# Second products of the experts three units behind the first ones instead of two, in a two-block transformer kernel on eight cores

## The chip, the cores and the metric

The kernel runs on all 8 cores of one Trainium2 chip. Every core computes 512 of the 4096 tokens and the halo of 320 tokens ahead of them that it needs itself, so no core waits for another. The metric is the device time of the slowest core in microseconds (us). Each core has a TensorE (PE, matmuls; its weight loads are shown apart as PEld), a VectorE (DVE), a ScalarE (ACT), a GpSimd (POOL) and a SyncE (SP) that issues the DMA transfers here. Each engine works through its own instructions in the order in which they are written, and engines wait for each other on semaphores.

## What is computed

Two adaptive-layer-norm blocks. The change touches the second half of the first block, a mixture of eight experts over all tokens in the window, of which the reference says:

```python
gates = mask / (jnp.sum(mask, axis=-1, keepdims=True) + EPS)
h = jax.nn.gelu(jnp.einsum('bsd,edh->besh', x, W1) + b1[None, :, None, :], approximate=False)
out = jnp.einsum('besh,ehd->besd', h, W2) + b2[None, :, None, :]
y = jnp.einsum('bse,besd->bsd', gates, out)
```

D is 256, the hidden width H is 512, E is 8 experts, and the gates are the two largest probabilities of a softmax over the experts. Every expert is computed for every token, and the gate (often zero) multiplies its result. Before it stand four layers of linear attention with a feed-forward part, behind it a gated linear attention and a routed feed-forward part.

## The kernel before

The stage is the function `experts` (lines 1144 to 1667). Each fp32 operand is split into a high part in the fast fp32 format and a low part (what is left), and a product is three matmuls: high weight by high data, low weight by high data, high weight by low data. With 256 input channels in two chunks that makes six matmuls for one 128-row block of a product (`products`, lines 117 to 127).

The window is two tiles: A with 320 tokens (the halo) and B with 512 (the core's own). The list STEPS holds 16 steps, one expert and one tile each: n = 0 to 7 are experts 0 to 7 on A, n = 8 to 15 are experts 7 to 0 on B. Each step has HC = 4 units, the four blocks of 128 hidden channels. The units are numbered q = 4n + c. A unit is:

- F(q), the first product (`first_product`, lines 1477 to 1486): six matmuls into PSUM bank 0 or 1. It waits until unit q-2 has been read from its bank. F(4n), the first of a step, waits also for the low part of the first weight half of step n (the semaphore split_first, line 1482).
- G(q), two GELUs on ACT (lines 1359 and 1360), of which the second writes the high part h_h. They wait for F(q).
- R(q), the low part of the hidden block (`rest`, line 1218): hf minus h_h, on POOL in the steps of tile A (n under FIRST = 8) and on DVE in those of tile B.
- S(q), the second product (`second_product`, lines 1454 to 1475): four matmuls that need G(q), at lines 1470 and 1471, and two that need R(q), at line 1474. They add into a pair of banks that alternates from step to step. Its last matmul counts up the semaphore w2_mm.

The hidden blocks h_h, hf and h_l have R_HID = 4 buffers. The weights have two buffers w_h and w_l by step. Before step n+1 its weights are split during step n: the high parts on ACT (`high`, line 1294; half k = 0 holds the weights of the first product, k = 1 those of the second), the low parts (`low`, line 1224) on DVE for k = 0 in tile A, and on POOL otherwise. Steps 8 and 9 take the weights that steps 7 and 6 left, so nothing is split for them. `high(n + 1, 0)` stands on ACT right behind G(4n+1), and `high(n + 1, 1)` right behind G(4n+2); both wait until w2_mm is 4n, which is until S(4n-1), the last second product of the step before, has ended. In `low` and `high` nothing else waits for the second products.

Other work of the stage lies between the units. On PE: `turn_gates(A)` behind unit 5; `tokens(B)` (which waits until ACT has written the gates of A) ahead of F(8); `channels(B)` (which waits for DVE's normalisation of tile B) ahead of F(16); `logit_product(B)` ahead of F(24); `halo(n)` in steps 9 to 15 behind c = 1. On ACT: `gates_out(A)` behind `high(2, 0)` in step 1; `normal(B)` behind step 4; the sigmoids of `halo(11)` (lines 1331 and 1334) ahead of G(47), with a table load on each side. On DVE: `low` stands at c = 1; behind it `measure(B)` in step 2 and the normalisation of B in step 3; then `gated(n - 1)` (line 1580: reads the second products' banks and multiplies by the gates, whose tiles come back by DMA from gate_rows) at c = 2 and `add(n - 1)` at c = 3; in step 12 and 13 the scans and reciprocals of the halo (lines 1612 to 1628).

Of the kernel before, what the change touches and what calls it, by code (L numbers as in the profile page):

```python
# [46 lines left out]
HC = H0 // P  # L47
# [58 lines left out]
def wait(eng, sem, count):  # L106

    if count > 0:
        eng.wait_ge(sem, count)


def weight(buf, at, chunk, width, out):
    a = at + chunk * width + out * P
    return buf[:, a:a + P]
# [109 lines left out]
def deviation(pool, m, rstd, veps, w):  # L224

    nb = len(blocks(w))
    return pool.tensor_tensor(rstd[:, 0:nb], veps[:, 0:nb], m.minus_half[:, 0:nb], ALU.pow)  # L227
# [909 lines left out]
def experts(nc, m, io, gate_rows):  # L1137
# [7 lines left out]
    with ctx:  # L1145
# [35 lines left out]
        NSTEPS = len(STEPS)  # L1181
# [2 lines left out]
        LOAD_OF = [LOADS.index(n) if n not in HELD else 2 * E0 - 1 - n for n in range(NSTEPS)]  # L1184

        FIRST = 8
        SPLIT_FIRST = 2

        GLA_STEPS, GLA_HALO = range(E0 - 2, E0 + 2), E0 + 1
# [6 lines left out]
        def tile(n):  # L1196
            return WINDOW_TILES[STEPS[n][1]]

        def half(n):
            return n % 2 if n < E0 else (n + 1) % 2  # L1200
# [5 lines left out]
        def wait_rest(eng, q):  # L1206

            if q < FIRST * HC:
                eng.wait_ge(s["hl_first"], q + 1)
            else:  # L1210
                eng.wait_ge(s["hl_s"], q + 1 - FIRST * HC)

        def rest(eng, q):
            w, r = tile(q // HC)[1], q % R_HID
            eng.wait_ge(s["h_s"], q + 1)

            wait(eng, s["w2_mm"], q + 1 - R_HID)
            return eng.tensor_tensor(h_l[:, r, 0:w], hf[:, r, 0:w], h_h[:, r, 0:w].bitcast(F32), ALU.subtract)

        def low(eng, n, k):  # L1220

            l = LOAD_OF[n]
            eng.wait_ge(s["split_hi"], 2 * l + k + 1)
            return eng.tensor_tensor(w_l[:, half(n), HALVES[k]], raw[l % R_RAW][:, HALVES[k]], w_h[:, half(n), HALVES[k]].bitcast(F32), ALU.subtract)
# [27 lines left out]
        def _(pool):  # L1252
# [11 lines left out]

            for n in range(SPLIT_FIRST):
                low(pool, n, 1).then_inc(s["split_last"], 1)
            for n, (e, t) in enumerate(STEPS):
                if n == 3:
                    normal(B)
                if n == GLA_HALO:  # L1270
# [4 lines left out]
                    deviation(pool, m, m.rstd_a, m.veps_a, HALO).then_inc(s["halo_rs"], 1)  # L1275
                if n < FIRST:
                    for c in range(HC):
                        rest(pool, n * HC + c).then_inc(s["hl_first"], 1)
                if SPLIT_FIRST <= n + 1 < NSTEPS and n + 1 not in HELD:
                    if t == B:  # L1280
# [7 lines left out]
        def _(act):  # L1288
            def high(n, k):
                l = LOAD_OF[n]  # L1290
                act.wait_ge(m.we_in[l % R_RAW], 16 * (l // R_RAW + 1))

                wait(act, s["w2_mm"], HC * (n - 1))
                act.activation(w_h[:, half(n), HALVES[k]], raw[l % R_RAW][:, HALVES[k]], ACT.Identity).then_inc(s["split_hi"], 1)
# [50 lines left out]

            for n in range(SPLIT_FIRST):
                for k in range(2):
# [3 lines left out]
            for n, (e, t) in enumerate(STEPS):  # L1351
                w = tile(n)[1]
                for c in range(HC):
# [6 lines left out]
                    act.activation(h_h[:, q % R_HID, 0:w], ps[:, c % R_H, 0:w], ACT.Gelu, bias=b1).then_inc(s["h_s"], 1)  # L1360
                    if SPLIT_FIRST <= n + 1 < NSTEPS and n + 1 not in HELD and c in (1, 2):
                        high(n + 1, c - 1)
# [19 lines left out]
        def _(pe):  # L1382
            def tokens(t):
                a, w = WINDOW_TILES[t]
                if t == B:

                    pe.wait_ge(s["nm"], 1)
                    pe.wait_ge(s["gt_s"], 1)
                pe.wait_ge(s["x_s"], t + 1)
                to_tokens(pe, ps, 6, x[:, :, a:a + w], w, ident).then_inc(s["tr"], 1)  # L1390

            def channels(t):
                pe.wait_ge(s["nm"], t + 1)
                to_channels(pe, ps, (2, 6)[t], yn[:, t], WINDOW_TILES[t][1], ident).then_inc(s["back"], 1)

            def logit_product(t):
                a, w = WINDOW_TILES[t]

                pe.wait_ge(s["nl_s"], t + 1)
                products(pe, ps[:, (4, 6)[t], 0:w], [(wg_h[:, c * P:(c + 1) * P], wg_l[:, c * P:(c + 1) * P], n_h[:, c, a:a + w], n_l[:, c, a:a + w])  # L1400
                                                     for c in range(KC)]).then_inc(s["lg_mm"], 1)

            def turn_logits(t):
                a, w = WINDOW_TILES[t]
                pe.wait_ge(s["lg_s"], t + 1)
                for b, r in blocks(w):
                    mm = pe.transpose(ps[0:r, (5, 7)[t], b * E0:(b + 1) * E0], logits[:, a + b * P:a + b * P + r], ident[0:E0, 0:E0])
                mm.then_inc(s["turned"], 1)

            def turn_gates(t):  # L1410
                pe.wait_ge(s["gates_s"], t + 1)
                for b, r in blocks(WINDOW_TILES[t][1]):
                    mm = pe.transpose(ps[0:E0, (7, 6)[t], b * P:b * P + r], gates[0:r, t, b], ident[0:r, 0:r])
                mm.then_inc(s["gt_mm"], 1)
# [39 lines left out]
            def second_product(q):  # L1454
                n, c = divmod(q, HC)
                u, w, r = half(n), tile(n)[1], q % R_HID
                if c == 0:

                    pe.wait_ge(s["split_last"], LOAD_OF[n] + 1)
                    wait(pe, s["eb_s"], n - 1)  # L1460
                    if n == 0:

                        pe.wait_ge(s["nl_s"], 1)
                    if n == 1:

                        pe.wait_ge(s["pre_s"], 1)
                outs = [ps[:, 2 + 2 * (n % 2) + k, 0:w] for k in range(KC)]
                pe.wait_ge(s["h_s"], q + 1)
                for k in range(KC):
                    pe.matmul(outs[k], weight(w_h[:, u], WE_2, c, D, k), h_h[:, r, 0:w], start=c == 0, stop=False)  # L1470
                    pe.matmul(outs[k], weight(w_l[:, u], WE_2, c, D, k), h_h[:, r, 0:w], start=False, stop=False)
                wait_rest(pe, q)
                for k in range(KC):
                    mm = pe.matmul(outs[k], weight(w_h[:, u], WE_2, c, D, k), h_l[:, r, 0:w], start=False, stop=c == HC - 1)
                mm.then_inc(s["w2_mm"], 1)

            def first_product(q):
                n, c = divmod(q, HC)
                (a, w), u = tile(n), half(n)
                if c == 0:  # L1480

                    pe.wait_ge(s["split_first"], LOAD_OF[n] + 1)

                wait(pe, s["h_s"], q + 1 - R_H)
                products(pe, ps[:, c % R_H, 0:w], [(weight(w_h[:, u], WE_1, k, H0, c), weight(w_l[:, u], WE_1, k, H0, c), n_h[:, k, a:a + w], n_l[:, k, a:a + w])
                                                   for k in range(KC)]).then_inc(s["w1_mm"], 1)
# [7 lines left out]
            for n in range(NSTEPS):  # L1494
                if n == 2:
                    tokens(B)
                if n == 4:
                    channels(B)
                if n == 6:
                    logit_product(B)  # L1500
                for c in range(HC):
                    q = n * HC + c
                    first_product(q)
                    if q >= 2:
                        second_product(q - 2)
                    if (n, c) == (0, 0):
                        turn_logits(A)
                    if (n, c) == (1, 1):
                        turn_gates(A)
                    if (n, c) == (7, 0):  # L1510
                        turn_logits(B)
                    if (n, c) == (8, 1):
                        turn_gates(B)
                    if c == 1:
                        halo(n)
            for q in range(NSTEPS * HC - 2, NSTEPS * HC):
                second_product(q)
            keep_busy(pe, ps, 7, ident, 16)

# [1 line left out]
        def _(dve):  # L1521
# [118 lines left out]
            normal_rest(A)  # L1640
            for n in range(SPLIT_FIRST):
                low(dve, n, 0).then_inc(s["split_first"], 1)
            for n, (e, t) in enumerate(STEPS):
                for c in range(HC):
                    if n >= FIRST:
                        rest(dve, n * HC + c).then_inc(s["hl_s"], 1)
# [5 lines left out]
                    if c == 1:  # L1652
                        if t == A and n + 1 >= SPLIT_FIRST and n + 1 not in HELD:
                            low(dve, n + 1, 0).then_inc(s["split_first"], 1)
# [543 lines left out]
```

## Time and profile before

| | |
|---|---|
| median of 3 runs | 1585.85 us (1584.67 to 1586.27) |
| the profiled execution | 1585.19 us, span of its slowest core (core 7) 1583.5 us |
| spans of the cores | 1576.6 to 1583.5 us |
| busy: PE, PEld, DVE, ACT, POOL | 1417.1, 1181.0, 953.8, 909.1, 698.8 us |
| PE busy | 89% of the span |
| the stage of the experts | from about 1217 to 1407 us of core 7's span |

A row of the timeline gives the start in us from the begin of the span, the length in us, the engine, the line of the kernel, the operation, the tiles written and read, and in brackets how long the engine had been idle and what released it. Matmuls are pipelined, so a row's length is longer than the distance to the next one. `eh_h`, `eh_l` and `ehf` are h_h, h_l and hf; `we_h` and `we_l` are w_h and w_l.

### The profile page before, as it was taken

To read this page: it belongs to the slowest core of one execution; us is meant where nothing else is said; L and a number is where in the kernel's file an instruction comes from. 1 tells how busy PE (TensorE), PEld (TensorE's weight loads), DVE (VectorE), ACT (ScalarE), POOL (GpSimd) and SP (SyncE) were. 2 spreads that over 40 slices of the span, in tenths; PEclk is the share of its full clock that TensorE was granted. 3 is DMA by queue.
4 is the path that set the end of the run, shared out by engine and by line. 5 is a ranking of instruction groups with operands and counts; after the bars stand their busy time and mean duration, and the time that the engine had idled before them with its cause. 6 is when DMAs were issued, how large, how long until landed. Compare 5 with 4: busy or idle time off the path is not lost. (4 is left out here: it accounts for less than half of the span.)

```text
span 1583.5 us, 23589 instructions; the slowest of 8 cores (1576.6 to 1583.5 us)
## 1 busy us (share of the span) xinstructions
PE 1417.1 (89%) x7301; PEld 1181.0 (75%) x7301; DVE 953.8 (60%) x1758; ACT 909.1 (57%) x1485; POOL 698.8 (44%) x527
## 2 busy tenths in 40 slices
PE   5997899998987999998979999999888899987697
PEld 5776777777776777787767777777776898776575
DVE  5467787753666777745676787636642566746411
ACT  2686665665875656656865655657553676543211
POOL 2443456455424455545424555455343574325111
PEclk8799999999999999999989999999999999998899
DMA  6120000000110000000100000000300433030000
GB/s 208 49 63 3 1 1 1 1 1 1 48 34 1 1 1 1 1 0 14 51 17 1 1 1 1 1 1 25 106 30 0 141 107 107 28 120 17 1 1 14
DMA packets 15809, 47.58 MB, mean 30 GB/s; under 512 B 1204, under 2 KB 6716, under 8 KB 12872
## 3 DMA queue, kind: packets, MB, share of 16 engines
q1 hardware_dynamic: 15688, 46.07, 9.3%
q8 instruction: 63, 1.03, 0.3%
q14 instruction: 58, 0.48, 0.1%
HBM read 45.52 MB, written 0.55 MB: 29 GB/s over the span
## 5 line engine op out<-in xcount | busy, mean ns | idle before, releaser
L590 POOL TENSOR_TENSOR h_l<-hf,h_h 128x512 fp32r<-128x512 f32 (+2 forms) x232 | 277.5, 1204 | 223.0 <-ACT h_h L746 222.6
L121 PE MATMUL ps<-x_h,whi 128*128 128x512 f32 (+2 forms) x824 | 311.3, 382 | 18.3 <-ACT h_h L746 7.1
L743 ACT ACTIVATE hf<-ps,prm 128x512 f32<-128x512 f32 (+2 forms) x232 | 149.0, 642 | 303.9 <-PE ps L126 221.4
L122 PE MATMUL ps<-x_h,wlo 128*128 128x512 f32 (+2 forms) x824 | 302.0, 371 | 0.0
L126 PE MATMUL ps<-x_l,whi 128*128 128x512 f32 (+2 forms) x824 | 242.4, 376 | 27.6 <-DVE x_l L1046 21.8
L126 PEld LDWEIGHTS ps<-x_l,whi 128*128 128x128 f32 x824 | 149.2, 193 | 64.4 <-issue 39.4
L121 PEld LDWEIGHTS ps<-x_h,whi 128*128 128x128 f32 x824 | 159.0, 193 | 47.5 <-issue 22.1
L122 PEld LDWEIGHTS ps<-x_h,wlo 128*128 128x128 f32 x824 | 159.2, 193 | 23.8
L885 PE MATMUL ps<-h_h,whi 128*128 128x512 f32 (+2 forms) x464 | 171.1, 373 | 0.0
L886 PE MATMUL ps<-h_h,wlo 128*128 128x512 f32 (+2 forms) x464 | 170.1, 371 | 0.0
L1020 DVE RECIPROCAL V<-V 128x512 f32<-128x512 f32 (+2 forms) x50 | 146.1, 2921 | 5.2
L746 ACT ACTIVATE h_h<-ps,prm 128x512 fp32r<-128x512 f32 (+2 forms) x232 | 148.1, 638 | 0.0
L889 PE MATMUL ps<-h_l,whi 128*128 128x512 f32 (+2 forms) x464 | 135.8, 374 | 6.6 <-POOL h_l L590 6.4
L558 POOL TENSOR_TENSOR x_l<-xcur,x_h 128x1024 fp32r<-128x1024 f32 (+3 forms) x32 | 68.7, 2150 | 84.7 <-DVE x_h L937 84.7
L568 POOL TENSOR_TENSOR v_l<-V,v_h 128x512 fp32r<-128x512 f32 (+2 forms) x50 | 61.0, 1223 | 99.0 <-ACT v_h L689 99.0
L637 ACT ACTIVATE neg<-ps,nprm 128x512 f32<-128x512 f32 (+3 forms) x130 | 80.1, 642 | 42.9 <-PE ps L126 42.1
L889 PEld LDWEIGHTS ps<-h_l,whi 128*128 128x128 f32 x464 | 83.2, 191 | 28.0 <-issue 13.1
L885 PEld LDWEIGHTS ps<-h_h,whi 128*128 128x128 f32 x464 | 88.9, 192 | 15.6
L886 PEld LDWEIGHTS ps<-h_h,wlo 128*128 128x128 f32 x464 | 88.8, 191 | 15.4
L227 POOL TENSOR_TENSOR rstd_a<-veps_a,minus_half 128x4 f32<-128x4 f32 (+2 forms) x37 | 36.0, 972 | 111.6 <-DVE veps_a L215 95.0
L1046 DVE TENSOR_TENSOR x_l<-x,x_h 128x512 fp32r<-128x512 f32 (+2 forms) x58 | 42.9, 757 | 69.9 <-ACT x L708 69.8
L149 PE MATMUL ps<-ident 128*128 128x128 f32 x599 | 80.7, 296 | 2.0 <-DVE tot L1003 2.0
(326 smaller groups left out, 2963.2 us busy)
## 6 DMA issues: line engine op xcount, KB each, us to landing
xcur<-in_wmoe SPq DMA_DIRECT2D x9, 1024.0 KB, 5.4
stage_b<-in_wl SPq DMA_DIRECT2D x16, 320.0 KB, 3.0
wide<-in_wmoe SPq DMA_DIRECT2D x5, 1024.0 KB, 5.5
xt<-in_x SPq DMA_DIRECT2D x8, 512.0 KB, 8.8
stage_b<-in_wl SPq DMA_DIRECT2D x16, 256.0 KB, 2.7
xcur<-in_wf SPq DMA_DIRECT2D x4, 1024.0 KB, 11.1
wide<-in_wmod SPq DMA_DIRECT2D x2, 1536.0 KB, 14.6
stage_a<-in_wl SPq DMA_DIRECT2D x4, 768.0 KB, 5.3
```

The lines of the kernel that those rows point to most:

```text
L121: pe.matmul(out, wh, mh, start=start and i == 0, stop=False)
L122: pe.matmul(out, wl, mh, start=False, stop=False)
L126: mm = pe.matmul(out, wh, ml, start=False, stop=stop and i == k - 1)
L149: pe.transpose(ps[:, bank, 0:P], ident[:], ident[:])
L590: pool.tensor_tensor(h_l[:, n % R_HH, 0:w], hf[:, n % R_HF, 0:w], h_h[:, n % R_HH, 0:w].bitcast(F32), ALU.subtract).then_inc(s["h_l_s"], 1)
L637: act.activation(out[:, c, 0:w], ps[:, bank + c, 0:w], ACT.Relu, bias=vec(L, bias, c, nprm), scale=-1.0).then_inc(done, 1)
L743: act.activation(hf[:, n % R_HF, 0:w], ps[:, n % R_BANK, 0:w], ACT.Gelu_apprx_tanh, bias=vec(L, "b1", n))
L746: act.activation(h_h[:, n % R_HH, 0:w], ps[:, n % R_BANK, 0:w], ACT.Gelu_apprx_tanh, bias=vec(L, "b1", n)).then_inc(s["h_s"], 1)
L885: pe.matmul(ps[:, 2 + c, 0:w], wh, h_h[:, n % R_HH, 0:w], start=n == 0, stop=False)
L886: pe.matmul(ps[:, 2 + c, 0:w], wl, h_h[:, n % R_HH, 0:w], start=False, stop=False)
L889: mm = pe.matmul(ps[:, 2 + c, 0:w], weight(whi, W_2, n, D, c), h_l[:, n % R_HH, 0:w], start=False, stop=n == FC - 1)
L1020: dve.reciprocal(out, out).then_inc(s["rec_s"], 1)
```

## The change

The second product follows the first three units behind instead of two: S(q-3) stands behind F(q) where S(q-2) stood. Behind the last step three second products are left instead of two. Nothing else is moved: the same instructions run, and each engine other than PE has them in the same order.

```diff
         FIRST = 8
+
+        BEHIND = 3
         SPLIT_FIRST = 2
...
                     first_product(q)
-                    if q >= 2:
-                        second_product(q - 2)
+                    if q >= BEHIND:
+                        second_product(q - BEHIND)
...
-            for q in range(NSTEPS * HC - 2, NSTEPS * HC):
+            for q in range(NSTEPS * HC - BEHIND, NSTEPS * HC):
                 second_product(q)
```

## Rows read from the trace of the kernel before

**Rows 1.** The cores: span and mean granted clock of core 7.

```profile
core 7: 1583.5 us, clock 0.958
```

**Rows 2.** PE's waits, 1215 to 1410 us: total us, times, longest.

```profile
PE ps L121 <- ACT eh_h L1360: 3.1, 3, 1.8
PE ps L1474 <- DVE eh_l L1218: 2.7, 2, 2.0
PE ps L1474 <- POOL eh_l L1218: 2.5, 2, 1.9
...
PE ps L1470 <- DVE eeb L1580: 0.4, 1, 0.4
```

**Rows 3.** Busy time by stretch: PE, PEld, DVE, ACT, POOL, then clock.

```profile
1236.00:1240.00 4.00, 3.84 (x16) 3.87 (x17) 2.40 (x8) 1.80 (x5) 2.67 (x3) 0.57 0.57 238
1264.00:1267.00 3.00, 3.00 (x14) 2.96 (x13) 1.56 (x4) 0.95 (x2) 1.22 (x3) 0.50 0.03 14
1353.00:1357.00 4.00, 4.00 (x27) 3.63 (x26) 3.75 (x6) 1.51 (x2) 2.29 (x1) 1.00 0.00 0
1372.00:1377.00 5.00, 5.00 (x15) 3.95 (x16) 4.76 (x6) 1.27 (x2) 2.02 (x1) 0.66 0.00 0
```

**Rows 4.** Timeline of ACT: high(14, 0) in step 13.

```profile
1367.67 1.06 ACT L1294 ACTIVATE we_h<-wide 128x1024 fp32r<-128x1024 f32 x1 [0.93 <-PE ps L1474]
```

**Rows 5.** Timeline, step 4: high(5, 0), low(5, 0), starts of F(19) and F(20).

```profile
1271.06 1.06 ACT L1294 ACTIVATE we_h<-xcur 128x1024 fp32r<-128x1024 f32 x1
...
1272.22 1.23 DVE L1224 TENSOR_TENSOR we_l<-xcur,we_h 128x1024 fp32r<-128x1024 f32 x1 [6.55 <-ACT we_h L1294]
...
1272.55 0.31 PE L121 MATMUL ps<-n_h,we_h 128*128 128x320 f32 x1
...
1274.31 0.31 PE L121 MATMUL ps<-n_h,we_h 128*128 128x320 f32 x1
```

**Rows 6.** Timeline, steps 10 and 11: high(11, 0), low(11, 0), F(44), end of S(43), F(45).

```profile
1327.30 1.06 ACT L1294 ACTIVATE we_h<-wide 128x1024 fp32r<-128x1024 f32 x1
...
1328.50 2.39 POOL L1224 TENSOR_TENSOR we_l<-wide,we_h 128x1024 fp32r<-128x1024 f32 x1 [2.83 <-ACT we_h L1294]
...
1333.53 0.40 PE L121 MATMUL ps<-n_h,we_h 128*128 128x512 f32 x1
...
1335.86 0.62 PE L1474 MATMUL ps<-eh_l,we_h 128*128 128x512 f32 x2
1336.32 0.40 PE L121 MATMUL ps<-n_h,we_h 128*128 128x512 f32 x1
```

**Rows 7.** Timeline of PE, step 0: starts of S(0) and F(3).

```profile
1233.33 0.31 PE L1470 MATMUL ps<-eh_h,we_h 128*128 128x320 f32 x1
...
1236.16 0.47 PE L121 MATMUL ps<-n_h,we_h 128*128 128x320 f32 x1 [1.77 <-ACT eh_h L1360]
```

**Rows 8.** Timeline, steps 1 and 2: gates_out(A) on ACT, gated(0) on DVE.

```profile
1244.27 0.41 ACT L1318 ACTIVATE wide<-ps 8x320 f32<-8x320 f32 x1
...
1251.67 1.01 DVE L1580 SCALAR_TENSOR_TENSOR eeb<-ps,prm,gate_tiles 128x320 f32<-128x320 f32 x2 [5.96 <-DMA gate_tiles<-gate_rows]
```

**Rows 9.** Timeline, step 3: DVE's normalisation of B, and channels(B) on PE.

```profile
1261.73 1.90 DVE L220 TENSOR_SCALAR r_yn<-ps,mv_b,rstd_b 128x256 f32<-128x256 f32 x4
...
1265.78 1.65 PE L142 MATMUL ps<-ident,r_yn 128*128 128x128 f32 x8
```

**Rows 10.** Timeline, step 5: normal(B) begins on ACT, F(22), low(6, 0).

```profile
1274.60 0.81 ACT L1301 ACTIVATE xcur<-ps,modc 128x512 f32<-128x512 f32 x1
...
1278.40 0.38 PE L121 MATMUL ps<-n_h,we_h 128*128 128x320 f32 x1 [0.41 <-ACT eh_h L1360]
...
1280.20 1.90 DVE L1224 TENSOR_TENSOR we_l<-wide,we_h 128x1024 fp32r<-128x1024 f32 x1
```

**Rows 11.** Timeline, step 11: table load of the halo's sigmoids, and F(49).

```profile
1344.83 1.28 ACT L1331 ACT_TABLE_LOAD   x1
...
1350.38 0.48 PE L121 MATMUL ps<-n_h,we_h 128*128 128x512 f32 x1 [0.96 <-ACT eh_h L1360]
```

## The prediction

> **What bounds the kernel now.** I read the cores first: core 7 sets the time, at a clock of 0.958 [rows 1]. Then the list of waits and the timeline of all engines for the expert stage, since the change touches nothing outside it. The reader is to see how little PE waits there: between the units, 3.1 us for GELUs, 2.7 and 2.5 us for the low parts R(q) and 0.4 us for gated(0) [rows 2], 8.7 us in all out of some 175. Units run back to back otherwise, F and S together 1.76 us apart in tile A (from F(19) to F(20)) [rows 5] and 2.79 us in tile B (from F(44) to F(45)) [rows 6]. So PE sets the pace, and the most that a better order can give is those 8.7 us and what they cost in clock. The windows show the second: the granted clock is at its lower level (1.2 of 2.4 GHz) in part or all of 1236 to 1240, 1264 to 1267 and 1372 to 1377 us, behind waits of 1.8, 1.9 and 2.0 us, and stays at the upper level behind the one of 0.96 us [rows 2, 3, 11]. At half speed for about 3.4 us each, such a stretch costs 1.7 us.
>
> **What the change moves.** The matmuls are the same and every F(q) keeps its place in PE's order; each S(q) comes one F and one S later. Two things follow. R(q) and gated have 1.76 or 2.79 us more until PE needs them, so their waits go. But w2_mm counts S(4n-1) one unit later as well, and ACT's high(n+1, 0) waits for it, with G(4n+2), high(n+1, 1) and in some steps more queued behind. That this wait is real is seen where S(51) is late: high(14, 0) starts at 1367.67, released by line 1474 [rows 4].
>
> **The boundary of a step.** Take t = 0 at the start of F(4n+3). In the new order S(4n-1) stands right ahead of it. The end of a second product lies 0.16 us behind the start of the F that follows (1335.86 + 0.62 against 1336.32) [rows 6]. A hand-over between engines takes 0.10 to 0.15 us (1271.06 + 1.06 to 1272.22; 1327.30 + 1.06 to 1328.50) [rows 5, 6]. So high(n+1, 0) runs from 0.31 to 1.37. In tile A DVE's low needs 1.23 [rows 5], to 2.70, and F(4n+4) can start at 2.84 instead of 1.76: PE idles 1.1 us. In tile B low is on POOL and takes 2.39 [rows 6]: to 3.90, F(4n+4) at 4.04 instead of 2.79, idle 1.25 us. Today the same chain ends early: low(5, 0) at 1273.45 with F(20) at 1274.31, and low(11, 0) at 1330.89 with F(44) at 1333.53 [rows 5, 6]. That slack of 0.7 and 2.5 us is less than the 1.8 and 3.7 us by which the chain's start moves (from 1271.06 to 0.31 behind 1272.55, and from 1327.30 to 0.31 behind F(43), 2.80 ahead of 1333.53). There are twelve such boundaries, into steps 2 to 7 and 10 to 15.
>
> The six into tile B cost 6 x 1.25 = 7.5 us. DMAs don't enter: SP loads weights three splits ahead, and a load that is issued 2 us later has two steps left.
>
> The six into tile A differ, since other work stands between S(4n) and F(4n+4):
> - Into steps 5 and 7: 2 x 1.1 = 2.2 us. Into step 6 the logit product (six matmuls of 512, as long as half of 2.79) covers it: 0.
> - Into step 2: tokens(B), eight transposes as in channels(B), which took 1.65 us at the lower clock [rows 9], so some 0.8, covers most: 0.3.
> - Into step 3: gates_out(A), now at 1244.27 [rows 8], stands behind high(2, 0), which waits for S(3) until about 1245.7 and ends at 1246.7. So the gates' DMAs (SP's queue) start some 2.4 us later, and the tiles that land before 1251.67 now [rows 8] land near 1254.0. gated(0) ends near 1255.1, where S(8) would start at 1254.4: 0.85 us. On DVE add(0), 1.0 us, and low(3, 0) follow, to 1257.3, with F(12) free at 1256.15: 1.25 us. Together 2.1. Bounds: 1.1, the plain boundary, and 3.2, if the tiles take 1.1 us longer.
> - Into step 4: DVE's normalisation of B, 1.90 us [rows 9], stands behind low(4, 0) and so runs from 2.7 to 4.5; channels(B) waits for it until 4.6 instead of 1.76: 2.85. It then covers F(16). Bounds 1.1 and 2.85.
>
> Two blocks of ACT are reached later with less slack. In step 4 G(19) ends at 4.0 behind F(19) and normal(B) takes 4 x 0.66 us (from 1274.60 to G(20)), so G(20) ends at 7.6 and F(22), free at 6.4, waits 1.3 us instead of 0.41 [rows 10]: 0.9 more. In step 11 high(12, 1) ends 3.6 us behind F(47); from the table load to F(49) are 5.55 us [rows 11], so F(49) starts at 9.2 instead of 6.85, a wait of 2.3 us in place of 0.96.
>
> At the start F(3) waits until 1236.16 for G(1), which a table load delays; S(0) at 1233.33 fills 0.9 us of that today [rows 7], and in the new order it stands behind F(3). PE idles 0.9 us longer, and pays it back as one more S at the end: +0.9.
>
> **The sum.** Added: 7.5 + 2.2 + 0.3 + 2.1 + 2.85 + 0.9 + 2.3 + 0.9 = 19.05 us. Removed: 2.7 + 2.5 + 0.4 of rows 2 and the 0.96 that the 2.3 replaces, 6.56 us. Net +12.5 us. Clock: three lowered stretches today; in the new order I expect three again, behind the waits at F(3), channels(B) and F(49), which are the ones of over 1.8 us, and none behind R(52): 0, with 3.4 us either way as bounds. The profiled execution becomes 1585.19 + 12.5 = 1597.7; the median of the runs stands 0.66 above it, so 1598.3.
>
> **A rule against it.** low(6, 0) took 1.90 us where the usual is 1.23 [rows 5, 10], while POOL was in its R(q). The Trainium skill, in "SBUF — State Buffer", section "Who interferes with whom", says that a DVE instruction with two SBUF inputs contends with a GpSimd instruction that reads SBUF, and that whichever issued first holds the port while the other fully blocks. By that rule the length of low is a matter of what the other engine runs at that moment, and the sum would be that of the second rival; by the plain rows it stays as above.
>
> **The rivals.**
> 1. The later second products pay, and the boundary is covered: 1585.85 - 5.6 for the waits for R(q) and gated, - 3.4 for two stretches of clock = 1576.9 us, faster. It needs twelve chains to end within the slack: from the release by S(4n-1) to F(4n+4) in under 1.76 and 2.79 us. It decides at the length of high plus low; both would have to shrink, from 2.3 to 1.2 us in A. For it: the waits it removes are real [rows 2]. Against: rows 4 to 6. Chance 3%. A balance of the two within 0.2%, +-3.2 us: 2%.
> 2. DVE and POOL get in each other's way at the boundaries: where low of either engine starts behind an instruction of the other, it is 0.67 us longer (1.90 - 1.23 [rows 5, 10]), at nine uncovered boundaries 6.0 us: 1604.3. For it: DVE has gated and add right there. Against: in A, POOL's next R(q) would start at about 2.4, when low is nearly done. Chance 10%.
> 3. The clock falls behind the short stalls too. Twelve boundaries, of which eight with 1.1 to 1.25 us of idling, at 1.7 us each are 13.6 us more: 1611.9. Against: 0.96 us did nothing [rows 3, 11]; 1.25 is nearer to that than to 1.8. Chance 8%.
> 4. Half of it: a hand-over is shorter or ACT catches up, and a boundary costs 0.6 us: eight of them 4.8 us less, 1593.5. Chance 12%.
>
> **How the numbers follow.** The forecast, 1598.3, has 65%. Its own bounds: down 1.0 and 1.75 for steps 3 and 4, and 3.4 for clock, 1592.1; up 1.1 and 3.4, 1602.8. With rivals 2 and 4 the range is 1591.5 to 1605.5; outside are rivals 1 and 3 and the balance, 13%, and the edges. A measurement of this kernel can tell about 0.2%, 3.2 us, from no change. Faster by more: 3%. Within: 2%. Slower by more: 95%.
>
> **What would show it.** ACT's line 1294, which waits for line 1474 once today, should do so at all twelve boundaries; PE's line 121 should have waits released by DVE's line 1224 near 1.1 us and by POOL's near 1.25 us (none today), and line 142 one of 2.8 us behind DVE's line 220. Line 1474 should wait for nobody. F(49) should wait some 2.3 us for line 1360. If line 1294 starts as early as today, the mechanism is wrong; if its waits are there and F(4n+4) is on time, the slack was misread; if the idle is right and the time isn't, the clock did it.

## The result, and the profile after

| | before | three units behind |
|---|---|---|
| median | 1586.06 us (4 runs) | 1600.56 us (4 runs) |
| ratio to before, 95% interval | | 1.0092 (1.0068 to 1.0116) |
| spans of the cores, profiled execution | 1576.6 to 1583.5 us | 1589.3 to 1599.1 us |
| expert stage, F(0) to the end of S(63), over the cores | 172.1 to 175.0 us | 185.6 to 186.4 us |

The forecast was 1598.3 us. The change made the kernel slower by 14.5 us. The stage lengths are worked out from the timeline of each core: on the slowest core before (core 7) F(0) starts at 1230.05 and S(63) ends at 1404.84, 174.8 us; on the slowest core after (core 1) it is 186.4 us. All rows of after below are of core 1. Lines of the changed kernel are two higher than before: 1361 and 1362 are the GELUs, 1220 is `rest`, 1296 `high`, 1226 `low`, 1472 and 1476 the second product. In the kernels with the early release below, the lines behind 1296 are one or more higher again. In some executions of every kernel the cores of one die show a lower granted clock and take longer; the ratios leave such slow executions out, the medians do not.

The cores after (beside rows 1):

```profile
core 1: 1599.1 us, clock 0.970
...
core 7: 1589.3 us, clock 0.961
```

PE's waits in the stage, 1215 to 1425 us (total, times, longest), the answer to rows 2, and ACT's waits from 1229 to 1418 us:

```profile
PE ps L121 <- ACT eh_h L1362: 7.8, 5, 2.7
PE ps L121 <- POOL we_l L1226: 5.7, 5, 1.1
PE ps L142 <- DVE r_yn L220: 4.1, 2, 2.9
PE ps L121 <- DVE we_l L1226: 3.1, 3, 1.1
...
PE ps L1472 <- DVE eeb L1582: 0.6, 1, 0.6
```

```profile
ACT we_h L1296 <- PE ps L1476: 33.7, 12, 5.0
```

The low parts R(q), 5.2 us of waiting in rows 2, are gone. In their place PE waits for `low` of POOL and DVE, which it never did before, and ACT's `high` waits for a second product at all twelve boundaries. Without the 1.1 us that channels(A) waits ahead of the loop, these rows add up to 20.2 us in 15 stops (a stop is one wait of PE), against 8.7 us in 8 stops before.

An ordinary boundary in each tile, from the timeline, to be held beside rows 5 and 6: the last matmuls ahead of F(19), F(19), high(5, 0), low(5, 0), F(20), F(21); then F(43), high(11, 0), low(11, 0 and 1, merged), F(44).

```profile
1275.85 0.46 PE L1476 MATMUL ps<-eh_l,we_h 128*128 128x320 f32 x2
1276.14 0.31 PE L121 MATMUL ps<-n_h,we_h 128*128 128x320 f32 x1
1276.40 1.06 ACT L1296 ACTIVATE we_h<-xcur 128x1024 fp32r<-128x1024 f32 x1 [1.63 <-PE ps L1476]
...
1277.57 1.23 DVE L1226 TENSOR_TENSOR we_l<-xcur,we_h 128x1024 fp32r<-128x1024 f32 x1 [5.30 <-ACT we_h L1296]
...
1279.05 0.38 PE L121 MATMUL ps<-n_h,we_h 128*128 128x320 f32 x1 [0.98 <-DVE we_l L1226]
...
1280.88 0.31 PE L121 MATMUL ps<-n_h,we_h 128*128 128x320 f32 x1
...
1338.26 0.40 PE L121 MATMUL ps<-n_h,we_h 128*128 128x512 f32 x1
1338.52 1.06 ACT L1296 ACTIVATE we_h<-wide 128x1024 fp32r<-128x1024 f32 x1 [3.75 <-PE ps L1476]
...
1339.72 5.20 POOL L1226 TENSOR_TENSOR we_l<-wide,we_h 128x1024 fp32r<-128x1024 f32 x2 [6.54 <-ACT we_h L1296]
...
1342.35 0.47 PE L121 MATMUL ps<-n_h,we_h 128*128 128x512 f32 x1 [1.13 <-POOL we_l L1226]
```

The chain is the one worked out: second product, 1.06 us of high, 1.23 of low (2.4 on POOL), next step. F(19) to F(20) is 2.91 us instead of 1.76, so the boundary costs 1.15; F(43) to F(44) is 4.09 instead of 2.80, 1.3. The idle that the rows show (0.98 and 1.13) is 0.17 us less than that, as the last matmul before is modelled to last past the point where the next could start. Behind the stop F(20) to F(21) is 1.83 instead of 1.76. At these boundaries a stop thus costs some 0.24 us more than its row says.

The special steps: high(2, 0), the gates of A, gated(0), S(8) and F(12); then low(4, 0), DVE's normalisation of B and channels(B); then the sigmoids' table load and F(49).

```profile
1246.54 1.06 ACT L1296 ACTIVATE we_h<-xcur 128x1024 fp32r<-128x1024 f32 x1 [2.20 <-PE ps L1476]
1247.51 0.41 ACT L1320 ACTIVATE wide<-ps 8x320 f32<-8x320 f32 x1
...
1254.94 1.01 DVE L1582 SCALAR_TENSOR_TENSOR eeb<-ps,prm,gate_tiles 128x320 f32<-128x320 f32 x2 [6.01 <-DMA gate_tiles<-gate_rows]
...
1256.21 0.39 PE L1472 MATMUL ps<-eh_h,we_h 128*128 128x320 f32 x1 [0.62 <-DVE eeb L1582]
...
1258.46 0.39 PE L121 MATMUL ps<-n_h,we_h 128*128 128x320 f32 x1 [1.14 <-DVE we_l L1226]
...
1265.27 1.45 DVE L1226 TENSOR_TENSOR we_l<-xcur,we_h 128x1024 fp32r<-128x1024 f32 x1 [0.38 <-ACT we_h L1296]
...
1266.63 1.89 DVE L220 TENSOR_SCALAR r_yn<-ps,mv_b,rstd_b 128x256 f32<-128x256 f32 x4
1268.67 1.94 PE L142 MATMUL ps<-ident,r_yn 128*128 128x128 f32 x8 [2.91 <-DVE r_yn L220]
...
1356.04 1.28 ACT L1333 ACT_TABLE_LOAD   x1
...
1361.60 0.48 PE L121 MATMUL ps<-n_h,we_h 128*128 128x512 f32 x1 [1.87 <-ACT eh_h L1362]
```

The clock, in windows of after (busy PE, PEld, DVE, ACT, POOL, then clock; beside rows 3), the last line being all that follows the stage:

```profile
1238.00:1241.00 3.00, 3.00 (x14) 3.00 (x13) 1.15 (x5) 0.95 (x2) 1.83 (x3) 0.55 0.05 22
1268.00:1271.00 3.00, 2.33 (x11) 2.36 (x12) 2.90 (x5) 0.00 (x0) 2.73 (x2) 0.50 0.02 5
1361.00:1365.00 4.00, 3.40 (x17) 2.89 (x18) 3.12 (x7) 2.89 (x5) 0.00 (x0) 1.00 0.54 227
...
1417.38:1599.10 181.72, 144.08 (x808) 117.76 (x806) 61.76 (x102) 43.63 (x60) 43.71 (x26) 0.89 0.09 33
```

The sum of the stage closes: 20.2 - 8.7 = 11.5 us of idle, 7 more stops at 0.24 are 1.7, one lowered stretch fewer (two instead of three) gives back 1.7: 11.5, against 186.4 - 174.8 = 11.6 measured. It closes on the mean of all eight cores too, which is the fairer comparison: idle goes from 8.6 to 20.0 us, stops from 7.6 to 14.5, lowered stretches from 2.1 to 1.9 a core, together 12.7 us, and the stage from 173.3 to 186.1 us, 12.8. The rest of the 15.6 us between the two slowest spans lies outside the stage: F(0) starts 0.9 us later, and what follows the stage takes 181.7 us at a clock of 0.89 where core 7 took 178.7 before (0.91) and 179.0 after. Over the cores that part took 177.7 to 180.9 us before and 178.8 to 181.7 after, so it differs as much from core to core, and nothing here shows that the change moved it.

### The profile page after: what moved, and what is told of

It is laid out like the page before. It is cut to its first block and busy times, and to the rows that moved or that the text cites. A ratio compares the mean times of both kernels' runs of the same rounds, so it can differ in the third digit from the quotient of the medians.

```text
span 1599.1 us, 23589 instructions; the slowest of 8 cores (1589.3 to 1599.1 us)
## 1 busy us (share of the span) xinstructions
PE 1417.4 (89%) x7301; PEld 1178.6 (74%) x7301; DVE 956.9 (60%) x1758; ACT 909.4 (57%) x1485; POOL 700.1 (44%) x527
## 3 DMA queue, kind: packets, MB, share of 16 engines
q8 instruction: 63, 1.03, 0.3%
## 5 line engine op out<-in xcount | busy, mean ns | idle before, releaser
L227 POOL TENSOR_TENSOR rstd_b<-veps_b,minus_half 128x4 f32<-128x4 f32 (+2 forms) x36 | 46.8, 1300 | 78.1 <-DVE veps_b L215 56.6
```

## The experiments

The theory: the cost is the late release of the weight buffer, S(4n-1) to high(n+1, 0) to low to F(4n+4), and nothing else about the longer distance. The rival: the distance itself costs. Ratios are to the kernel before on the same chip.

**An early release, three units behind.** The first half of the weight buffer is read by first products alone, and ACT reaches `high(n + 1, 0)` only behind G(4n+1), when they have all ended. So that half needs no wait:

```diff
-                wait(act, s["w2_mm"], HC * (n - 1))
+                if k == 1:
+                    wait(act, s["w2_mm"], HC * (n - 1))
```

> Three units behind as in the changed kernel, but ACT's high(n+1, 0), which writes the weights of the first products alone, no longer waits for the last second product of step n-1; only high(n+1, 1), which writes the second products' weights, does. Theory (the late release of the weight buffer is the cost): the idling of PE at the twelve boundaries (1.0 to 1.7 us each in the changed kernel) is gone, F(49) waits some 1.3 us, F(3) 2.7 us as in the changed kernel, nobody waits for the low parts R(q); PE idles 5 us in the stage instead of 19.9, and the time is 1579 to 1584 us, under the kernel before. Rival (to keep a fourth unit open costs by itself, through banks, buffers or ports): the boundaries go but other waits take their place, and the time stays at 1592 us or more.

Measured: median 1584.76 us, just above the range, ratio 0.9986 (0.9977 to 0.9995), a little faster than before. PE's waits (core 2):

```profile
PE ps L121 <- ACT eh_h L1363: 4.8, 4, 2.7
PE ps L142 <- DVE r_yn L220: 3.2, 2, 2.0
...
PE ps L121 <- DVE we_l L1226: 1.6, 1, 1.6
```

No boundary waits but F(12), and the stage takes 168.1 to 173.5 us. With one wait undone, all of the change's cost is gone while the distance stays at three: the rival falls. What I had too low is the idle: 8.5 us, not 5. Channels(B) waits 2.0 us and F(12) 1.6, both for DVE, which is still busy with what the gate tiles hold up.

Two things come together at channels(B). The 1.9 us that S(12) waited for POOL's R(12) [rows 2] are gone, so PE comes there 34.05 us behind F(0) instead of 35.73. And DVE ends the normalisation 35.91 us behind F(0) instead of 33.58: the gate tiles came 1.0 us later, and low(4, 0), next to POOL's low parts, took 1.90 us (first line) instead of 1.23. On core 6 the tiles came 1.9 us earlier than on core 2 and low(4, 0) took 1.23 us (second line); channels(B) waits 0.55 us, all of PE's idle is 5.6 us as expected, and the stage is the shortest, 168.1 us.

```profile
1262.78 1.90 DVE L1226 TENSOR_TENSOR we_l<-xcur,we_h 128x1024 fp32r<-128x1024 f32 x1
```

```profile
1255.12 1.23 DVE L1226 TENSOR_TENSOR we_l<-xcur,we_h 128x1024 fp32r<-128x1024 f32 x1
```

**The early release, two units behind**, the same edit with BEHIND = 2.

> The same relaxed wait with the second products two units behind, as in the kernel before. Theory: the wait ended last there only once on ACT (0.9 us), so nothing changes: 1585 to 1587 us, PE's waits for the low parts stay (2.7 and 2.5 us). Rival (the relaxed wait is a gain of its own, whatever the distance): it is as fast as the first of these runs.

Measured: median 1588.11 us, ratio 1.0011 (0.9992 to 1.0030): no difference. On core 3 PE waits as before, 2.5 us for POOL's low parts and 2.4 for DVE's, and the release by itself gains nothing where it was hidden.

**A late release, two units behind.** BEHIND = 2, and

```diff
-                wait(act, s["w2_mm"], HC * (n - 1))
+                wait(act, s["w2_mm"], HC * (n - 1) + 1 if n > 1 else 0)
```

> Two units behind as in the kernel before, but ACT's split of the weights of step n+1 waits for one second product more, S(4n), which at distance two stands where S(4n-1) stands at distance three. Nothing but the release is made late. Theory: the boundaries idle 1.1 us each in tiles A and B as in the changed kernel, channels(B) waits some 2.9 us and F(49) some 1.9, and the time is 1596 to 1601 us, about as the changed kernel. Rival (the distance itself costs, the release is hidden): 1585 to 1588 us.

Measured: ratio 1.0128 (1.0099 to 1.0157), from three executions of four (median of all 1609.44 us), some 1606 us, slower than expected and, by its stage, than the change itself. PE's waits (core 0):

```profile
PE ps L121 <- POOL we_l L1226: 7.0, 6, 1.3
PE ps L121 <- ACT eh_h L1362: 4.6, 3, 1.9
PE ps L142 <- DVE r_yn L220: 3.8, 2, 2.7
PE ps L1472 <- DVE eeb L1582: 3.1, 1, 3.1
PE ps L1476 <- POOL eh_l L1220: 2.0, 2, 1.0
...
PE ps L1476 <- DVE eh_l L1220: 0.9, 1, 0.9
```

The boundary waits are the same, so the release makes them without the distance. The number was missed since at distance two the waits of lines 1472 and 1476 come on top (6.0 us here, 0.6 in the change), while others are shorter, so that PE idles 22.6 us on this core, and in 17 to 20 stops instead of 14 or 15 over the cores. The stage takes 188.4 to 191.9 us, against 185.6 to 186.4 with three: the third unit gives back some 5 us of what the late release takes.

**Three units behind in tile A alone.** Behind F(32) two second products catch up, and tile B runs two behind.

```diff
-                    if q >= BEHIND:
+                    if q >= BEHIND and n < E0:
                         second_product(q - BEHIND)
+                    if q == E0 * HC:
+                        second_product(q - BEHIND)
+                    if n >= E0:
+                        second_product(q - 2)
```

> Three units behind in the eight steps of tile A alone; the first unit of tile B catches up with two second products, and tile B is as in the kernel before. Theory: the terms add by tile. Tile A of the changed kernel idles 10.6 us against 5.1 before, with one lowered clock stretch fewer on some cores: 1589 to 1593 us. In tile B PE's waits are those of before: F(49) 1.0, low parts on DVE 0.6 and 2.0 us, and no boundary idles. Rival (the cost is in tile A alone, where the slack is smallest, and the waits of tile B only follow from it): 1598 us or more.

Measured: median 1595.02 us, ratio 1.0065 (1.0044 to 1.0085). The stage takes 180.6 to 181.4 us: of the 12.8 us by which the change lengthens it on the mean of the cores (173.3 to 186.1), 7.7 are tile A's and 5.1 tile B's. The waits of tile B are those of rows 2: line 1476 waits twice for DVE, 2.6 us. Expected were 3 to 7 us more than before and measured some 10, 1.0065 of 1586; I had left out the 0.24 us of a stop and had counted on a lowered stretch fewer, where six of the eight cores show three. By the stage, tile B carries 5.1 us of the cost, so the rival, that all of it is tile A's, falls.

**The two special steps.** The changed kernel with `gates_out(A)` ahead of `high(2, 0)` on ACT, and `normal(B)` ahead of `low(4, 0)` on DVE.

```diff
+                    if (n, c) == (1, 1):
+                        gates_out(A)
                     if SPLIT_FIRST <= n + 1 < NSTEPS and n + 1 not in HELD and c in (1, 2):
                         high(n + 1, c - 1)
...
-                    if (n, c) == (1, 1):
-                        gates_out(A)
...
+                        if n == 3:
+                            normal(B)
                         if t == A and n + 1 >= SPLIT_FIRST and n + 1 not in HELD:
                             low(dve, n + 1, 0).then_inc(s["split_first"], 1)
...
-                        if n == 3:
-                            normal(B)
```

> The changed kernel (three units behind, high(n+1, 0) waits for S(4n-1)) with two orders mended: ACT writes the gates of A before high(2, 0), and DVE normalises tile B before low(4, 0). Theory: the waits at F(12) (1.3 us) and ahead of channels(B) (3.1 us) are what stands behind the late split there; with the orders mended F(12) waits the plain 1.0 and channels(B) some 0.5, with a plain boundary possibly at F(16) in its place. PE idles some 17 us in the stage instead of 19.9, and a lowered clock stretch goes: 1595.5 to 1599 us. Rival (the queue on ACT and DVE is not what delays them, but POOL's deviation and the DMA): the waits stay and the time is that of the changed kernel, 1600 us or more.

Measured: median 1600.81 us, ratio 1.0039 (1.0008 to 1.0070), some 1592 to 1595 us by the two medians of before (1586.06 and, on this chip, 1589.25), at or under the lower edge of the range; stage 182.2 to 182.5 us, 3.7 less than the change. Channels(B) waits 0.6 us instead of 2.9 (the line below, core 4, holds the 1.1 us of channels(A) too), S(8) not at all, F(12) 1.3, F(16) 0.2, and one lowered stretch is left instead of two.

```profile
PE ps L142 <- DVE r_yn L220: 1.7, 2, 1.1
```

So the two queues delayed those steps, and they made 2.5 us of idle (17.4 instead of 19.9 on most cores) and a stretch of clock.

**Release and order.** The early release, both orders of the kernel above, and on DVE `measure(B)` in step 1, where DVE waits for the gate tiles anyway, and `low(3, 0)` ahead of `add(0)`; with three units behind, with two (BEHIND = 2), and with two in step 0 and three from then on (the last edit).

```diff
-                        if n == 2:
+                        if n == 1:
                             measure(B)
+                        if n == 2:
+                            add(0)
...
-                    if n and c == 3:
+                    if n > 1 and c == 3:
                         add(n - 1)
```

```diff
-                    if q >= BEHIND:
+                    if q in (2, 3):
+                        second_product(q - 2)
+                    if q > HC:
                         second_product(q - BEHIND)
```

> The early release of the first run with three units behind, the gates of A written before high(2, 0), and DVE's order changed: measure(B) in step 1 while DVE waits for the gate tiles, low(3, 0) before add(0), the normalisation of B before low(4, 0). Theory: what is left in the first run (1.6 us at F(12) and 2.0 at channels(B)) is DVE's queue behind the gate tiles, and goes; PE idles some 5 us (2.7 at F(3), 0.4, 0.6 and 1.1 behind ACT), one lowered clock stretch is left: 1578.5 to 1582 us. Rival (the gate tiles' landing sets it, whatever DVE's order): 1584 to 1586 us as the first run.

> The same kernel with the second products two units behind. It tells what the third unit is worth once the split is released early. Theory: PE waits again for low parts of POOL and DVE (some 0.6, 0.6 to 1.3, and 2.0 us or less, each with its refill), and gains 0.9 us at F(3): 1 to 3 us slower than with three, 1580 to 1585 us. Rival (all of the gain of the first run came from the early release, the distance is worth nothing): as fast as with three or faster.

> As the kernel with release and order mended, three units behind, but two in step 0 (S(0) and S(1) behind F(2) and F(3), none behind F(4)). Theory: the wait at F(3) falls from 2.7 to 1.8 us, as S(0) fills part of ACT's table load; 0.9 us faster than that kernel, 1577.5 to 1581 us, if the clock's stretch stays. Rival (F(3) is covered otherwise, or the wait reappears behind F(4)): no difference.

| | median, lowest | ratio to before (95%) | stage over the cores | PE's waits for R(q) |
|---|---|---|---|---|
| before, same chip | 1589.25, 1584.06 us | | | |
| three behind | 1588.41, 1578.82 us | 0.9969 (0.9941 to 0.9998) | 168.2 to 168.3 us | none |
| two behind | 1584.86, 1582.77 us | 0.9971 (0.9946 to 0.9997) | 169.0 to 170.6 us | 4.0 us |
| two, then three | 1580.36, 1579.84 us | 0.9921 (0.9889 to 0.9953) | 165.8 to 167.4 us | none |

PE's waits, first with three (core 5), then with two (core 1), then with two and three (core 5):

```profile
PE ps L121 <- ACT eh_h L1363: 4.9, 4, 2.7
...
PE ps L142 <- DVE r_yn L220: 1.5, 2, 1.1
...
PE ps L121 <- DVE we_l L1226: 0.6, 1, 0.6
```

```profile
PE ps L1477 <- DVE eh_l L1220: 2.4, 3, 1.3
...
PE ps L1477 <- POOL eh_l L1220: 1.6, 2, 1.0
```

```profile
PE ps L121 <- ACT eh_h L1363: 4.0, 4, 1.8
```

The wait for channels(B) falls to 0.3 us (1.1 of the 1.5 in the second line are channels(A)) and that at F(12) to 0.6, as the theory had it. The medians of the second and the third kernel lie in their expected ranges; that of the first lies 6 us above its own, which only its faster executions reach. In the profiled one, what follows the stage took 189.9 and 189.5 us on cores 4 and 5 and 178.2 to 178.8 on the others, so this median holds time that isn't the stage's.

The times don't part three units from two: the ratios are alike, and the medians stand the other way round. The stage lengths, each of one profiled execution, do, and nearly alike on all cores: the third unit is worth 2.3 us once the release is early (170.6 to 168.3 on seven cores), and two units in step 0 another 0.9 (168.3 to 167.4 on six), as the wait at F(3) falls from 2.7 to 1.8 us. The last kernel has the lowest median of all here. By its ratio it is some 12 us under the kernel before, by its stage 6.3 (167.0 against 173.3 on the mean of the cores), and by the lowest runs of both on that chip 4.2 (1579.84 and 1584.06). I take the 4 to 6 us as what is shown: the runs of before in that set spread up to 1602 us, which raises the ratio's base.

## Why the prediction was right, and where it was off

- **The boundary.** 1.1 us in A and 1.25 in B were forecast, 1.15 and 1.3 measured. The small difference is the hand-over back to PE: 0.25 us from the end of low(5, 0) to F(20) (1277.57 + 1.23 against 1279.05), where the working had 0.14, while high(5, 0) began 0.26 us behind F(19) and not 0.31. ACT's `high` waits at all twelve, and POOL and DVE release PE, as said. The experiments show this to be the cause: taken away, the cost goes; put at distance two, it comes.
- **Into step 2 and 3, the gates.** Forecast 0.3 and 2.1 us, measured nothing and 0.62 + 1.14. The eight transposes, put at 0.8 us for the upper clock, take 1.03 there (channels(B), core 0 before), so they cover more. The gates were written 3.2 us later (1247.51 against 1244.27 [rows 8]), 0.9 of it from this core's later start, and the tiles came at 1254.94, where the working had 1254.0 and the same 0.9 is to be added.
- **Into step 4.** 2.85 us forecast, 2.91 measured on core 1.
- **ACT's two blocks.** F(22) 0.94 us and F(49) 1.87, forecast 1.3 and 2.3. Both terms were some 0.4 us too large; F(32) waited 0.65 us, which the sum didn't have.
- **The start.** 2.7 us at F(3), forecast 1.8 + 0.9.
- **The waits removed.** The second product's line, 1474 before and 1476 now, never waits, as forecast. But that removal isn't all gain: with the early release PE comes to channels(B) 1.7 us earlier and waits 2.0 us there for DVE.
- **The clock, a step that failed.** "I expect three again, behind the waits at F(3), channels(B) and F(49)": there are two on core 1, and behind the 1.87 us at F(49) the clock stays at the upper level, on all eight cores. The three stretches counted for the kernel before are those of core 7, too: cores 1 and 3 have one, as neither the wait of 1.7 us for POOL nor that of 2.04 us for DVE lowered the clock there, while the one of 2.0 us did on the other six.
- **The stop itself, a term that was missing.** 0.24 us beyond the idle shown, 1.7 us for seven more stops. It and the clock cancel on the two slowest cores, so that a net of 11.5 us in the stage stands beside the 12.5 forecast; that they cancel is luck, and so is part of the nearness of the total. The remaining distance to 1600.56 us lies outside the stage, in the start and the clock of the slowest core.
- **Rival 2, ports.** It occurred in full once, into step 14, where PE waited 1.68 us instead of 1.14; at the other boundaries low(4, 0) alone was longer than usual, 1.45 us instead of 1.23. The timeline of after: high(14, 0), DVE's R(53), low(14, 0 and 1, merged), DVE's two multiplies of the halo, F(56):

```profile
1382.20 1.06 ACT L1296 ACTIVATE we_h<-wide 128x1024 fp32r<-128x1024 f32 x1 [2.85 <-PE ps L1476]
...
1383.40 0.69 DVE L1220 TENSOR_TENSOR eh_l<-ehf,eh_h 128x512 fp32r<-128x512 f32 x1 [0.24 <-DVE wide L1627]
1383.40 5.53 POOL L1226 TENSOR_TENSOR we_l<-wide,we_h 128x1024 fp32r<-128x1024 f32 x2 [7.33 <-ACT we_h L1296]
1384.01 5.27 DVE L1630 TENSOR_TENSOR wide<-wide,halo_ends 128x320 f32<-128x320 f32 x2
...
1386.57 0.47 PE L121 MATMUL ps<-n_h,we_h 128*128 128x512 f32 x1 [1.68 <-ACT eh_h L1362]
```

The row names ACT, but G(54) had ended 2.2 us before; low(14, 0) ended at 1386.32, after 2.92 us instead of 2.39, and DVE's two multiplies took 5.27 us, 0.89 in the kernel before. The Trainium skill, "SBUF — State Buffer", section "Who interferes with whom", has a DVE instruction with two SBUF inputs contend with a GpSimd one that reads SBUF, whichever issued first blocking the other; that agrees with this stretch. The price there was 0.5 us at one boundary, and not the 6 us that the rival would have needed. With the early release it was more: the 1.90 us of low(4, 0) shown above.
- **Rival 3, the clock behind each short stop,** is refuted: on core 1 after, none of the waits from 0.62 to 1.87 us was followed by a lower clock.

## What to carry to other kernels

Before a consumer is moved further behind its producer, look for who waits for the consumer to free a buffer, and follow that chain to the engine that sets the pace: here 5 us of waits went, and some 13 us came at the buffer's release (5.7, 3.1, 2.9 and 1.7). Where one semaphore frees a buffer with parts that are done at different times, free each part by what reads it last; only then did the greater distance pay, by 2.3 us of the stage. When a reordering takes a wait away, the engine comes earlier to its next wait, so ask whether what it needs there is ready before the whole wait is booked as a gain.

## What was not expected of the hardware

The same wait may or may not lower TensorE's clock, as the 2.04 us in the kernel before already show. In the last kernel PE waits 1.78 us at F(3) on core 0 and 1.79 on core 1; core 0's clock falls (first line), core 1's does not (the two lines of the second fence), and its stage is 1.5 us shorter, 165.9 us against 167.4.

```profile
1231.00:1234.00 3.00, 2.62 (x11) 2.65 (x12) 2.37 (x7) 2.01 (x5) 1.81 (x2) 0.65 0.38 158
```

```profile
1233.00:1236.00 3.00, 1.21 (x9) 1.08 (x8) 2.41 (x6) 2.63 (x5) 1.05 (x2) 1.00 1.01 418
1236.00:1239.00 3.00, 3.00 (x23) 3.00 (x22) 1.55 (x7) 1.96 (x5) 1.65 (x2) 1.00 0.22 93
```

So a term for the clock behind a wait of this length (1.7 to 2.0 us here) has two values, 0 and 1.7 us, and belongs into the range and not into the sum.
